# Where SyncE issues the expert weights, and the order of the loads of a half group, in an attention and mixture-of-experts kernel

**Profile.** How to read it: one execution, slowest core, us unless ns; L and a number is a source line. 1 busy time by engine, 2 the same in 40 slices (tenths; PEclk the granted TensorE clock), 3 DMA queues, 4 the chain that set the end, 5 groups by cost and what they waited for, 6 DMA issues and landing times.

```text
span 774.6 us, 17771 instructions
## 1 busy us (share of the span) xinstructions
PE 702.5 (91%) x5610; PEld 434.4 (56%) x5611; DVE 591.3 (76%) x1773; ACT 436.6 (56%) x892; POOL 327.7 (42%) x625
## 2 busy tenths in 40 slices
PE   2973599999999999999999999998899999999980
PEld 2552134444444444444444443543699999999980
DVE  5697999888888988988988898882456666666645
ACT  3542037877777776777777777678543333333330
POOL 2354025543653563464456356447123333333330
PEclk9976559999999999999999999999999999999995
DMA  7779932145224324413211211203122222222218
GB/s 158 167 197 273 195 60 58 41 104 114 66 67 108 85 51 105 108 34 102 74 48 44 69 53 41 65 16 121 18 46 50 51 51 45 50 49 50 51 34 325
DMA packets 114493, 66.74 MB, mean 86 GB/s; under 512 B 65804, under 2 KB 102924, under 8 KB 114428
## 3 DMA queue, kind: packets, MB, share of 16 engines
q1 hardware_dynamic: 99596, 50.12, 27.7%
q10 hardware_dynamic: 10512, 6.89, 4.2%
q0 software_dynamic: 4320, 8.92, 3.5%
HBM read 41.30 MB, written 24.19 MB: 85 GB/s over the span
## 4 chain that ended last, share of the span: by engine, by line
PE 74%; DVE 9%; DMA 6%; issue 3%; ACT 3%; POOL 3%; SPq 1%; POOLq 0%; ACTq 0%; DVEq 0%
PE ps L1230 16%; PE ps L1084 15%; PE ps L1131 15%; PE ps L1113 14%; PE ps L1240 8%; PE ps L1142 2%; DMA ks<-alibi_parts 2%; DMA vall<-routed 2%; DMA qs<-mt 1%; DVE mx L926 1%; POOL prob_sb L599 1%; DVE junk L921 1%; ACT prob_sb L700 1%; PE ps L1049 1%; PE ps L1212 1%
## 5 line engine op out<-in xcount | busy, mean ns | idle before, releaser
L700 ACT ACTIVATE prob_sb<-ps 128x512 f32<-128x512 f32 (+1 forms) x608 | 307.4, 577 | 106.8 <-PE ps L1113 81.4
L921 DVE CUSTOM_DVE_ANT_0 junk<-ps,causal_sb 128x256 bf16<-128x256 f32 (+3 forms) x512 | 218.5, 486 | 40.2 <-PE ps L1084 37.4
L1084 PE MATMUL ps<-ks,qs 99*128 99x512 bf16 (+3 forms) x768 | 233.2, 341 | 9.9 <-DVE mx L921 7.6
L1113 PE MATMUL ps<-qs,ks 127*128 127x128 bf16 (+4 forms) x1152 | 226.0, 275 | 3.7 <-DMA qs<-mt 2.2
L926 DVE TENSOR_REDUCE mx<-ps 128x1 f32<-128x512 f32 x256 | 157.2, 681 | 7.0 <-PE ps L1084 5.7
L599 POOL TENSOR_SCALAR_AFFINE_SELECT prob_sb<-prob_sb 128x512 f32<-128x512 f32 x128 | 79.5, 633 | 188.6 <-ACT prob_sb L700 188.6
L1131 PE MATMUL ps<-prob_sb,vs 128*32 128x512 f32 (+3 forms) x1536 | 156.8, 496 | 0.6 <-POOL prob_sb L599 0.3
L1084 PEld LDWEIGHTS ps<-ks,qs 99*128 99x128 bf16 x768 | 70.8, 99 | 125.9 <-DVE mx L921 37.5
L1113 PEld LDWEIGHTS ps<-qs,ks 102*128 102x128 bf16 (+1 forms) x1152 | 101.6, 98 | 69.7 <-ACT prob_sb L700 10.5
L1230 PE MATMUL ps<-row_t,prob_sb 128*128 128x128 f32 x1136 | 138.4, 275 | 1.1 <-DVE row_t L974 1.1
L1230 PEld LDWEIGHTS ps<-row_t,prob_sb 128*128 128x128 f32 x1136 | 132.5, 192 | 1.3 <-issue 1.3
(11 more groups left out here) (133 smaller groups left out, 499.1 us busy)
## 6 DMA issues: line engine op xcount, KB each, us to landing
qs<-q_split SPq DMA_DIRECT2D x96, 96.0 KB
ks<-k_split SPq DMA_DIRECT2D x96, 96.0 KB
slots<-padrow ACTq DMA_DIRECT2D x9, 520.0 KB, 10.7
row_x<-slots SPq DMA_DIRECT2D x144, 32.0 KB
q_split<-weights SPq DMA_DIRECT2D x10, 256.0 KB, 4.8
q_split<-prob_sb SPq DMA_DIRECT2D x10, 256.0 KB, 4.0
weights<-in_L_attn_x SPq DMA_DIRECT2D x4, 512.0 KB, 5.0
weights<-in_L_ffn_Wg SPq DMA_DIRECT2D x8, 256.0 KB, 2.9
```

What stands on the lines that cost most here:

```text
L700: nc.scalar.activation(prob[u % PROBS][:, h:h + heads, 0:n], ps[:, score_bank(g, j), 0:heads * n].rearrange("p (c t) -> p c t", c=heads), ...
L921: ins = nc.vector.tensor_tensor_reduce(out=junk[bank][:, k * n:(k + 1) * n], in0=src, in1=causal_sb[:, HALF - n:HALF], scale=1.0, scalar=N ...
L1084: last = nc.tensor.matmul(ps[:, bank_of("chunk", g, i), k * n:(k + 1) * n], qs[g % 2][0:ROW_MAX, qt // QT, h + k, (qt % QT) * P:(qt % QT + ...
L1113: last = nc.tensor.matmul(ps[:, score_bank(g, j), k * n + lo - q0:k * n + hi - q0], ks[g % 2][0:rows, kt // QT, h + k, (kt % QT) * P:(kt % ...
```

**Starting point.**

| what | value |
|---|---|
| time, median of 3 runs | 773.91 us (773.11 to 775.2) |
| the profiled execution's own time | 776.42 us |
| its span | 774.6 us |
| TensorE matmuls busy | 702.5 us (91%) |
| VectorE busy | 591.3 us (76%) |
| ScalarE busy | 436.6 us (56%) |
| GpSimd busy | 327.7 us (42%) |
| granted TensorE clock, mean | 0.947 |
| queue 1 (SyncE's transfers) | 50.12 MB, 27.7% of the DMA engines' span |
| chain that ended last | PE 74%, DVE 9%, DMA 6% |

**Reference program.**

```python
xn = _layernorm(x, axis=-1)
x = x + attn(xn, Wq, bq, Wk, bk, Wv, bv, Wo, bo) + ffn(xn, Wr, Wg, Wu, Wd)

# attn
attn = jnp.einsum('bhqd,bhkd->bhqk', q, k) * scale
attn = attn + alibi
attn = jnp.where(causal, attn, jnp.finfo(x.dtype).min)
p = jax.nn.softmax(attn, axis=-1)
out = jnp.einsum('bhqk,bhkd->bhqd', p, v).transpose(0, 2, 1, 3).reshape(b, t, c)
return out @ Wo + bo

# ffn, HIDDEN = 512
top_vals, top_idx = jax.lax.top_k(flat_x @ Wr, TOP_K)
h = jax.nn.silu(jnp.einsum('nc,ech->neh', flat_x, Wg)) * jnp.einsum('nc,ech->neh', flat_x, Wu)
eo = jnp.einsum('neh,ehc->nec', h, Wd) * DEPTH_SCALE
out = jnp.einsum('ne,nec->nc', combine, eo)
```

**Patch.** For every half, the ALiBi rows are loaded before the six loads of query and key parts. In groups 1 to 8, the three fetches of expert weights are issued after the loads of both halves of the group after the next, where they stood ahead of both.

```diff
                 done = s_load[par][hf]
+                sp.dma_start(ks[par][ROW_ONE:ROW_ZERO, hf, :, :].bitcast(u16),
+                             alibi[g, :, :, lo:lo + HALF]).then_inc(done, 16)
                 for i in range(PARTS):
                     rows = slice(i * PARTS * HD, (i + 1) * PARTS * HD)
                     sp.dma_start(qs[par][rows, hf, :, :],
...
                     sp.dma_start(ks[par][rows, hf, :, :],
                                  k_split[g, :, :, lo:lo + HALF].rearrange("h r t -> r h t")).then_inc(done, 16)
-                sp.dma_start(ks[par][ROW_ONE:ROW_ZERO, hf, :, :].bitcast(u16),
-                             alibi[g, :, :, lo:lo + HALF]).then_inc(done, 16)
-
...
                 if g == 0:
                     sp.wait_ge(s_v_ps, B)
-                if 1 <= g <= E:
-                    expert_weights(g - 1)
                 if g + 2 < G:
                     sp.wait_ge(s_score, exps_of(g, 7))
                     load(g + 2, 0)
                     sp.wait_ge(s_score, exps_of(g, UNITS - 1))
                     load(g + 2, 1)
+                if 1 <= g <= E:
+                    expert_weights(g - 1)
```

**Outcome.** The kernel needs nearly the same time, 0.44% more.

The change made the kernel slower: 777.76 us against 773.91 us (medians of 7 runs each), a ratio of 1.0044 with an interval of 1.0029 to 1.0060, so about 3.4 us on 773.91. Timed again on one chip with its parts, the same kernel came out at 1.0037 (1.0011 to 1.0063).

A forecast was written before the change was run, and what follows sets the result against it. The prediction took TensorE to bound the attention loop, busy in 91% of the span. It set 8 x 0.5 = 4 us lost against 2.8 us won, net +1.2 to +1.5 us on 773.91: 775.4 us, range 771.2 to 783 us.

The forecast's parts named there:

- held up by weights put ahead of them: Late rows of maxima, three transfers at a group boundary, queue behind 768 KB of weights: about half a microsecond late.
- each of the eight groups loses half a microsecond: In the eight groups that fetch weights, late rows of maxima cost 8 x 0.5 = 4 us.
- hardly any slack: Late rows land at about 197.3 to 197.9 us; the first score that reads them starts at 197.91 us.
- the weights were to land at 197.45 us: Third weight issue at about 192.45 us, behind the second half's loads, plus 5.0 us to landing.
- the likeliest case: Whole kernel within 0.3% of the time before, about 775.4 us; chance 0.40.
- The strongest way to slower: Weights drain behind the second half's remaining loads; rows 1.5 us late in eight groups: +9 us, about 783 us; slower 0.38.
- the queue's order holds the rows back: If the queue keeps order, late rows of maxima behind the weights come about half a microsecond late.
- The gain: Waits for a half's loads, holding weight loads of the maxima's matmuls in three places, go: up to 2.8 us.

**Why the prediction was right in part and wrong in part.**

The main cause of the 0.44% is the two parts of the change together. The ALiBi rows take SyncE 0.75 us to issue; put first in the second half's loads, they start the six large loads that much later, and the expert weights, now issued right behind, enter while those loads still drain. The late rows of maxima, three transfers of 4 KB issued 1.3 us later, then land in 2.2 to 3.5 us at seven of the eight group boundaries that follow a fetch, in place of mostly 1.7 us, and TensorE waits for them: 3.87 us more over the eight boundaries than before. With the ALiBi rows first in the second half only and the weights behind, the ratio to the kernel before was 1.0037; first in the first half only, 0.9982. That the pair causes the loss is shown by these runs; that it does so through the transfers that still drain is the reading that fits them: the weights land 0.6 to 0.8 us later with the whole change than with the weights moved alone (0.4 to 0.7 us in a second pair of traces).

- **That the late rows of maxima would be held up by weights put ahead of them: right.** The rows are where the loss is.
- **That each of the eight groups loses half a microsecond: right by luck.** The traces show 3.87 / 8 = 0.48 us on average, but from two terms that the forecast had wrong and that cancel. It took the rows to be half a microsecond late; their median landings at the eight boundaries were 2.2 to 3.1 us, on average about 1.1 us later than 1.7 us. And it took them to have hardly any slack, with a latest landing of 197.9 us; that counts from the end of the last issue, while landings are counted from its start. The rows land at 197.3 us, 0.6 us before the score that reads them. Its half microsecond doesn't follow from its own figures either: the weights were to land at 197.45 us, before 197.9 us.
- **Why the rows are that late: wrong in the likeliest case.** The forecast put it down to the 768 KB ahead in the queue alone, and kept the second half's loads where they stood. The step that failed is this one: it took the order within a half as no cost, saw it only as a help to the first half, and overlooked that it starts the second half's large loads 0.75 us later. With the weights moved alone the rows landed later too, in 1.7 to 2.7 us (medians, two traces), but most of that fell into the slack: the eight boundaries lost 2.36 and 2.76 us in two runs, just 0.7 and 1.1 us more than before the change, and the kernel was no slower (0.9989 and 1.0011, both intervals holding 1). At one boundary landings of up to 2.4 us cost nothing and those of up to 3.3 us, after the whole change, cost 1.06 us.
- **The strongest way to slower, weights that drain behind what is left of the second half's loads: this is the mechanism that the runs bear out, but not its size.** It was priced at 1.5 us in each of eight groups, +9 us in all. The rows were on average about 1.1 us late, some half a microsecond of it was free, and the longest single excess in the trace after was 1.06 us.
- **That the queue's order holds the rows back: not shown.** Fetched on ScalarE's queue, the weights delayed the rows as much or more (landings of 1.9 to 4.2 us). What the DMA engines still have to drain, whatever the queue, fits all runs; how the delay is split between the rows and the loads ahead of them stays open.
- **The gain: mechanism right, mis-sized.** The forecast counted 2.8 us, the waits of the weight loads. These overlap the matmuls in front, which themselves waited 1.3 us; the stretches of the loop that held them got shorter by 1.53 us in all. Nor are both parts needed for it: the ALiBi rows first, with the weights still ahead, removed all waits for loads, and so did the weights behind with the ALiBi rows last.
- **The sum.** The forecast said 4 - 2.8 = +1.2 to 1.5 us, 775.4 us, and no change that counts as the likeliest case. With the gain as measured it would have been 4 - 1.5 = +2.5 us. The measured ratio gives +3.4 us, inside the range and outside the 0.3% of the likeliest case. The two traces show 1.96 us of it in the loop. Another execution of the same kernel lost 7.34 us instead of 5.53 at the eight boundaries, so the size varies from run to run, and the rest isn't traced to a line.

With the weights fetched right behind the late rows, the loss went away: 0.9972 (0.9948 to 0.9995). So the traffic is harmless here; its place ahead of a small transfer with little slack isn't.

**What to carry to other kernels.**

Before bulk transfers are moved off one wait, look for the small transfer that is issued next behind them, and for its slack from landing to use: here, at one boundary, landings of up to 2.4 us in place of the usual 1.7 us still cost nothing, and those of up to 3.3 us cost 1.06 us. Take that slack from the landing itself, counted as the profile counts it, from the start of the issue. Count the time to issue as part of an order: a small load put first starts the loads behind it later (here by 0.75 us), even when the queue's bytes are the same. Try the parts of a change apart and together, since here neither was measurably slower alone and the pair cost 0.4%. Bulk that nobody waits for was best placed behind the small transfer.

**What was not expected of the hardware.**

- The 12 KB ALiBi load over three rows took 0.75 us to issue, a 96 KB load over 24 rows 0.38 us.
- Transfers of 4 KB that land in 1.7 us took up to 3.1 us at one boundary before the change and up to 3.4 us there with the weights fetched behind them, though in both no weights stood right ahead of them. The same shows in group 13, where none are fetched (3.2 us before the change, 2.8 us after). Some of the waiting of the kernel before comes from these; what they meet was not found.
